# Unread matrix products in front of TensorE's waits, in a kernel of four attention and feed-forward layers

## The edit

A helper issues `n` products of a 128x128 identity with 512 columns of a constant tile (bf16), into a bank that nothing reads at that time. It is called at nine places: in the attention with 16 heads of 8 (`masked` is the one of layer 1) before the value projection of batch 0, before the second unit's scores and before the first `maxima`; in the first attention before the first `maxima`; in the routed feed forward of layer 1 before `gate.ready`, `gate.total` and the units from 2 on; and in that of layer 2 before and after the first two `gate.turn`.

```diff
+        def keep_busy(pe, to, n):
+            for _ in range(n):
+                pe.matmul(to[:, :], eye16, drop[:, 0:4, :].rearrange("p a b -> p (a b)"), start=True, stop=True)
...  narrow attention (layers 1 and 3), tensor
                 for k in range(JOBS):
+                    if k == QK:
+                        keep_busy(pe, bank[O_BANK[0]], 16 if masked else 11)
                     project(0, k)
...
                 for u in range(AHEAD):
+                    if u == 1:
+                        keep_busy(pe, bank[O_BANK[0]], 4)
                     scores(u)
                     if u == 1:
+                        keep_busy(pe, bank[O_BANK[0]], 6)
                         maxima(0)
...  wide attention (layer 0), tensor
                 for u in range(1, AHEAD):
                     scores(u)
                     if u == 1:
+                        keep_busy(pe, bank[O_BANK], 8)
                         maxima(0)
...  routed feed forward (layer 1), tensor
                     if k >= 2:
+                        keep_busy(pe, bank[DOWNS[0]], 7)
                         gate.ready(pe, k - 2)
                     gate.turn(pe, k, bank[SPREADS[k % 2]])
+                keep_busy(pe, bank[DOWNS[0]], 18)
                 gate.total(pe, bank[TOTALS])
                 gate.ready(pe, 1)
                 gate.turn(pe, CHUNKS - 1, bank[SPREADS[(CHUNKS - 1) % 2]])
+                keep_busy(pe, bank[DOWNS[0]], 12)
                 for m in range(2, CHUNKS):
                     inner(m)
...  gated feed forward (layer 2), tensor
                     if m == 2:
                         pe.wait_ge(nrm_xt, nm.ready(B - 2))
+                        keep_busy(pe, bank[DOWNS[1]], 10)
                         for k in range(2):
                             gate.turn(pe, k, turn_bank(k))
+                        keep_busy(pe, bank[DOWNS[1]], 11)
                     if m < len(units):
                         inner(m)
```

## What the kernel has to compute

```python
x = x + _L0_xattn_ref(_layernorm(x), ctx, ctx, mask0, position_bias, Wq, Wk, Wv, Wo)   # 16 heads of 64
x = x + _L0_ffn_ref(_layernorm(x), ...)      # 16 experts of 512, top 4 by distance, gelu
x = x + _L1_xattn_ref(_layernorm(x), ...)    # 16 heads of 8, with mask and bias
x = x + _L1_ffn_ref(_layernorm(x), ...)      # 8 experts of 64, top 2, and a shared one, silu
x = x + _L2_xattn_ref(_layernorm(x), ...)    # retention, no softmax
x = x + _L2_ffn_ref(_layernorm(x), ...)      # 16 experts of 64, top 2, and a shared one, silu
x = x + _L3_xattn_ref(_layernorm(x), ...)    # 16 heads of 8, nothing masked
x = x + _L3_ffn_ref(_layernorm(x), ...)      # squared relu, ternary weights

# a softmax attention
scores = jnp.einsum('bhqd,bhkd->bhqk', q, k) / SCALE      # + bias, masked
attn = jax.nn.softmax(scores, axis=-1)
out = jnp.einsum('bhqk,bhkd->bhqd', attn, v)              # then @ Wo.T
# a routed feed forward (L2)
top_w, top_idx = jax.lax.top_k(x @ gate_w.T, TOP_K)       # softmax of top_w, spread to `dispatch`
h = jax.nn.silu(jnp.einsum('td,ehd->teh', xf, w1))
moe = jnp.einsum('teh,te,edh->td', h, dispatch, w2)       # + the shared expert
```

## Baseline

| | |
|---|---|
| time, median of 3 runs | 1461.74 us (1458.08 to 1470.87) |
| the profiled execution, time / span | 1470.09 / 1468.3 us |
| TensorE busy | 1320.7 us (90%), 14490 products |
| VectorE / ScalarE / GpSimd busy | 1039.0 (71%) / 899.1 (61%) / 912.6 us (62%) |
| mean granted clock of TensorE | 0.946 |
| chain that ended last | PE 60%, DVE 25%, issue 5%, POOL 5%, ACT 3%, DMA 1% |

### Profiler output for the unedited kernel

How to read it: one execution, slowest core, us unless ns; L and a number is a source line. 1 busy time by engine, 2 the same in 40 slices (tenths; PEclk the granted TensorE clock), 3 DMA queues, 4 the chain that set the end, 5 groups by cost and what they waited for, 6 DMA issues and landing times.

```text
span 1468.3 us, 37233 instructions
## 1 busy us (share of the span) xinstructions
PE 1320.7 (90%) x14490; PEld 813.5 (55%) x14582; DVE 1039.0 (71%) x2493; ACT 899.1 (61%) x1487; POOL 912.6 (62%) x879
## 2 busy tenths in 40 slices
PE   5899999997889999999978998987989899799988
PEld 3466566665667777777733333433667466344435
DVE  7888888888655444444758899886788377677774
ACT  4677787774769999999834444432133333465555
POOL 6788887876658899989857566612353020655535
PEclk9999999999999999999969999997979699799998
DMA  8000000001013210000101211000000000000000
GB/s 275 9 9 9 9 9 9 2 2 32 14 34 99 62 46 14 29 29 26 55 4 34 65 34 33 31 1 29 1 2 10 1 1 1 8 9 5 5 2 30
DMA packets 26082, 39.64 MB, mean 27 GB/s; under 512 B 7314, under 2 KB 13364, under 8 KB 25428
## 3 DMA queue, kind: packets, MB, share of 16 engines
q1 hardware_dynamic: 25364, 35.58, 7.6%
q0 software_dynamic: 576, 2.10, 0.7%
HBM read 38.72 MB, written 1.05 MB: 27 GB/s over the span
## 4 chain that ended last, share of the span: by engine, by line
PE 60%; DVE 25%; issue 5%; POOL 5%; ACT 3%; DMA 1%; SPq 0%; POOLq 0%; DVEq 0%; ACTq 0%
PE bank L1888 10%; PE bank L1825 10%; DVE sbuf L920 6%; PE bank L757 4%; DVE sbuf L330 2%; PE bank L2359 2%; PE bank L1264 2%; PE bank L709 2%; PE bank L2117 2%; PE bank L1368 2%; POOL sbuf L1216 2%; DVE sbuf L937 2%; PE bank L2338 2%; PE bank L1345 2%; PE bank L1296 2%
## 5 line engine op out<-in xcount | busy, mean ns | idle before, releaser
L1836 ACT ACTIVATE sbuf<-bank,sbuf 128x512 f32<-128x512 f32 (+1 forms) x512 | 322.3, 684 | 26.1 <-PE bank L1825 13.8
L1859 POOL TENSOR_TENSOR sbuf<-sbuf 128x512 f16<-128x512 f32 x256 | 305.0, 1200 | 52.4 <-ACT sbuf L1836 51.3
L1888 PEld LDWEIGHTS bank<-sbuf 128*128 128x128 f16 x3072 | 193.9, 98 | 60.8 <-issue 1.1
L310 POOL TENSOR_TENSOR sbuf<-sbuf 128x2 f32<-128x2 f32 (+1 forms) x48 | 39.8, 828 | 291.6 <-DVE sbuf L305 286.8
L1888 PE MATMUL bank<-sbuf 128*128 128x128 f16 x3072 | 214.1, 220 | 0.3 <-DVEq L1976 0.3
L1825 PE MATMUL bank<-sbuf 128*128 128x512 f16 x768 | 209.8, 383 | 0.0
L920 DVE TENSOR_REDUCE sbuf<-bank 128x4 f32<-128x1024 f32 x128 | 156.4, 1222 | 58.4 <-PE bank L709 43.5
L1971 DVE SCALAR_TENSOR_TENSOR sbuf<-bank,sbuf 128x128 f32<-128x128 f32 x256 | 71.7, 341 | 163.2 <-PE bank L1888 163.1
L1216 POOL TENSOR_TENSOR sbuf<-sbuf 128x512 f16<-128x512 f32 x128 | 148.2, 1178 | 56.9 <-ACT sbuf L1463 56.8
L757 PE MATMUL bank<-sbuf 128*32 128x256 f32 x2048 | 141.0, 395 | 1.6 <-ACT sbuf L857 1.6
L1210 POOL TENSOR_TENSOR sbuf<-sbuf 128x512 f16<-128x512 f32 x96 | 110.4, 1166 | 23.0 <-ACT sbuf L1451 22.9
(11 more groups left out here) (319 smaller groups left out, 2731.8 us busy)
## 6 DMA issues: line engine op xcount, KB each, us to landing
sbuf<-w SPq DMA_DIRECT2D x32, 256.0 KB, 2.9
sbuf<-bias_t SPq DMA_DIRECT2D x4, 1024.0 KB, 12.0
sbuf<-ctx_t SPq DMA_DIRECT2D x24, 128.0 KB, 2.4
sbuf<-bias_q POOLq DMA_DIRECT2D x4, 512.0 KB, 11.5
sbuf<-mask_t SPq DMA_DIRECT2D x8, 256.0 KB, 2.7
sbuf<-bias_t SPq DMA_DIRECT2D x8, 256.0 KB, 3.0
sbuf<-mask_q SPq DMA_DIRECT2D x8, 256.0 KB, 3.6
sbuf<-bias_q SPq DMA_DIRECT2D x8, 256.0 KB, 4.2
```

Source lines behind the costliest of these rows:

```text
L1836: last = act.activation(to, bank[u % 4][:, :], ACT.Gelu, bias=b1[p][:, f:f + 1], scale=1 / SCALE)
L1859: g.tensor_tensor(hid16[1][:, u % BUFS, :], hid[:, u % 4, :], hid16[0][:, u % BUFS, :], ALU.subtract)\
L1888: last = pe.matmul(bank[4 + out_no % 2][:, j * P:(j + 1) * P], hid16[h][:, u % BUFS, j * P:(j + 1) * P], w2_16[p][:, w, f * D:(f + 1) * D] ...
```

## Expected

The prediction took these stages to be bound by TensorE or a chain it starts. Savings of 5.5, 3, 4, 4 and 2.5 us made 19 us; less 3 us, that gave 1446 us, range 1437 to 1459 us.

## Measured

New time over old: 0.9895, so faster.

With the added products the kernel takes 1451.94 us (median of 8 executions, 1444.15 to 1457.36), the kernel before beside it 1463.85 us (8 executions). The recorded ratio is 0.9895, with a 95% interval of 0.9862 to 0.9929, which would be 15.4 us; the two medians alone lie 11.9 us apart, a ratio of 0.9919. A second series of the same two kernels gave 0.9915 (0.9885 to 0.9945), 12.4 us. The traced execution was one of the shortest of its series, 1444.27 us with a span of 1442.4 us, and the trace of before had been one of the longest, so that the 26 us between the two spans are twice what the medians show.

A forecast was written before the change was run, and what follows sets the result against it.

The forecast's parts named there:

- The direction and the mechanism: Whole kernel: faster, because TensorE's dense work behind its waits, at clock 0.50, would get full clock from the added products.
- Faster by over 1%: Whole kernel: chance 0.56 of a gain over 1%, beside 0.37 for within 1% and 0.07 for slower by over 1%.
- the groups fit their waits at full clock: At the added products: each group ends within its wait at full clock; 16 take 3.9 us of 4.69 us.
- The feared case: At the added products: clock falls before or during them, 0.44 us each, most groups overrun, kernel takes about 1473 us.
- The sum over the five stages: Gated and routed feed forward plus last, second and first attention: together 19 us saved.
- The gated feed forward: Gated feed forward, 1140 to 1160 us: half the busy time at half clock, 6.2 us, taken as 5.5 us saved.
- The attentions: Three softmax attentions: 4 us saved in the second, 4 us in the last, 2.5 us in the first.
- nearly without a pause at half clock: Where the change acts: after waiting for other engines, TensorE works almost continuously at clock 0.50.
- The routed feed forward: Routed feed forward before the gated one: twelve products save 2.3 us, with the small products about them 3 us.
- The 3 us taken off: Whole kernel: 3 us deducted from the 19 us for VectorE's backlog and clock drops that only move.

The follow-up runs named there:

- second trace of before: The kernel before, run again unaltered for another traced execution; 1463.33 us (one execution).
- fifth trace: The changed kernel, unaltered, in one more traced execution; 1451.76 us.

## Review

### Why the prediction was right, and the terms that were mis-sized

The main cause of the measured gain is TensorE's clock: the added products keep the engine busy while it waits, so that it goes on at full clock behind the wait instead of at half. With the added products cut from 512 columns to one, everything else alike, the kernel took 1.0016 (0.9987 to 1.0046) of its time before, and twelve 128x512 products behind a wait took 5.24 us; with 512 columns it takes 0.9895 (0.9862 to 0.9929), and those twelve take 2.75 us.

- The forecast was 1446 us, with 1437 to 1459 us as the range; measured were 1451.94 us. The direction and the mechanism were right. Faster by over 1% had the largest chance; 1.05% was measured by the recorded ratio, 0.8% by the medians, and the interval goes from 0.7 to 1.4%, so on which side of 1% the gain lies isn't settled.
- The step that the groups fit their waits at full clock held. 16 products took 3.62 us in front of the second attention's value products, where 4.69 us had been waited, and 1.24 us of waiting were left; 18 took 4.05 us in a wait of 4.82 us. Some groups did run partly at half clock, as four products in 1.91 us at the beginning of the second attention in five traces of six, but that beginning took 37.00 us in every one. The feared case, groups that overrun nearly everywhere and 1473 us, didn't come.
- The sum over the five stages, 19 us, is 19.7 us by the lengths of those stages in eleven traces, but in part because its terms were off in opposite ways. The gated feed forward was taken at 5.5 us and saves 8.3 us: the forecast stopped at 1160 us and left out a second half-clock piece behind it, 6.8 and 10.2 us long in the two traces of before, which is gone or down to 3.4 us in six of the seven traces with the products. With the 21 products there alone the kernel gained 8.2 us (ratio 0.9944, 0.9918 to 0.9971), and the stretch was 9.1 us shorter than in the second trace of before. The attentions were taken too high, at 10.5 us together where they save 7.9: 3.2 us for 4 in the second, 2.7 us for 4 in the last and 2.0 us for 2.5 in the first. In the second TensorE didn't work nearly without a pause at half clock, as the forecast had it for all stages: it was busy 6.44 us of 10. That VectorE's reductions of 1.23 us each and ScalarE's exponentials, which stand between TensorE's steps there, are what keeps the saving small is read from the timelines and not tested. The routed feed forward gave 3.4 us for 3.
- The 3 us taken off for VectorE's backlog and for drops that only move look too small, but the runs don't settle it. Beside 19.7 us of shorter stages stand a gain of 11.9 us by the medians, of 12.4 us by the second series and of 15.4 us by the first series' ratio, so that 4 to 8 us would have been the right amount. Yet the traces show no time given back: outside the five stages they have 1288.3 us in the mean of the five traces of the changed kernel, and 1287.7 us in that of the three traces without 512-column products. The difference lies between the traced executions and the others. Those three, the kernel before twice and that with one column once, took 1470.1, 1463.3 and 1470.6 us, in the mean 4 us above the 43 executions of before beside the experiments; the five of the changed kernel took 1448.8 us in the mean, 2 us below its 15 executions in two series. In which stage the other executions differ isn't shown; stretches without any added product differ by up to 6 us from one trace to the next, as the end of the second attention with 32.35 to 38.04 us.
- By the times, what is missing lies with the attentions' products: they alone gained 2.0 us (0.9986, 0.9963 to 1.001), at most 5.4 us, where their stages are 7.9 us shorter in the traces, while the feed forwards' alone gained 10.5 us (0.9928, 0.9902 to 0.9953) for 11.7 us. Why so little of the attentions' part arrives stays open.
- What a microsecond at half clock costs depends on the stage. In the second attention 16.4 us less at half clock brought 3.2 us, 0.2 us each; in the gated feed forward 21 us less brought 8.3 us, 0.4 us each; there TensorE works nearly without a pause. The Trainium skill ("TensorE: Matmul & The Clock Gate", Terms) puts the penalty at about the throttled time x (1 - K/N), which at 1.2 of 2.4 GHz is half of it. The traces here agree with that as an upper bound alone, with 0.2 to 0.4.

### What to carry to other kernels

Where TensorE waits a few microseconds for other engines and then works densely, look at the granted clock of the dense part, not at the wait; if it is at half, products that nobody reads, just short of the wait at full clock, can return up to 0.4 us for each microsecond at half. Put them first in front of the stages that TensorE bounds: here 21 of the 113 products brought 8.2 us, and 55 in the attentions, where VectorE stands in the chain, brought 2 us of time, not clear of nothing, for stages 7.9 us shorter in the traces. And before a sum is drawn from one trace, look at how the mean clock and the time vary between executions, since one pair of traces showed 26 us for a gain of 12.

### What the runs showed of the hardware

- The clock can fall while TensorE is busy. It did so at 1144.3 us of the changed kernel's fifth trace, during 16 products with 16 columns each, after 10 us at full clock in which it was busy for 9.53, and it stayed at half for 10.2 us in which the engine never paused. In three other traces of the same kernel it stayed up over the same products.
- One program, one input, and the clock falls in other places each time: the mean clock of the kernel before lay between 0.943 and 0.960 in 43 executions, with times of 1474.0 us and 1456.0 to 1456.5 us at the ends. Stretches without any half clock repeat to 0.1 us (304.40 to 304.43 us from 430 to 735 us in all eleven traces). The Trainium skill ("TensorE: Matmul & The Clock Gate", Part 1, What's actually happening) says that the clock's monitor runs free of the kernel's start and that the number of slow products varies from run to run; the traces agree.
- Added products at the beginning of a wait cost nothing where they end before it: the stretch of the second attention was 37.00 us with its first four at 1.37 us and with them at 1.91 us.
